# A five-pass graph kernel: three split tiles in half of the fifth pass's blocks, and transposes in the third

## What was changed

In the fifth pass, blocks whose `hi` part VectorE makes (every second squared block) get `SPLIT` = 3 split tiles instead of 2; the others keep 2. In the third pass the kept rows were multiplied with an eye and accumulated onto the product with `tall`; now they are transposed into the other half of the PSUM bank, and VectorE copies that half out, adds the two halves and then multiplies as before.

```diff
--- before.py
+++ after.py
@@ -244,6 +244,8 @@
             ph.tiles = SPLIT_TILES[v.s] if v.s > 1 or not v.paired else PAIRED_FIRST
             busy = any(name not in PE_STEPS for q in self.phases[max(ph.n - 1, 0):ph.n + 1] for _, name in q.steps)
             ph.hi_by_dve = ph.squared and (not busy if v.s <= 3 else squares % 2 == 1)
+            if v.s == 5 and ph.hi_by_dve:
+                ph.tiles = SPLIT
             if not v.whole:
                 counts["direct"] += 1
                 counts["hi_dve" if ph.hi_by_dve else "hi_act"] += 1
@@ -682,9 +684,11 @@
                     wait_turned_bank(w, "outer")
                     own = halves(r)
                     for k in range(TB):
-                        product(out[:, k * D:(k + 1) * D], tall[:, k * P:(k + 1) * P], wide[:, 1, :], k == 0)
+                        nc.tensor.matmul(out[:, k * D:(k + 1) * D], tall[:, k * P:(k + 1) * P], wide[:, 1, :],
+                                         start=True, stop=True)
                     for k in range(TB):
-                        last = product(out[:, k * D:(k + 1) * D], kept_rows(r)[:, k * P:(k + 1) * P], eye[own, own])
+                        last = nc.tensor.transpose(out[:, (TB + k) * D:(TB + k + 1) * D],
+                                                   kept_rows(r)[:, k * P:(k + 1) * P], eye[own, own])
                     last.then_inc(turned_outer, 1)
                 elif s == 4:
                     pe.wait_ge(lhs_dve[4], i + 1)
@@ -984,13 +988,15 @@
                     dve.wait_ge(*made(s + 1, r))
                     dve.sem_inc(turned_read, 1)
                 elif name == "outer":
-                    sums = t_bank(w, "outer")[:, 0:TB * D].rearrange("p (t c) -> p t c", t=TB)
+                    sums = t_bank(w, "outer").rearrange("p (a t c) -> p a t c", a=2, t=TB)
                     dve.wait_ge(turned_outer, i + 1)
                     pair = h[:, tiles(r), 2, :, :].bitcast(F32)
+                    nc.vector.tensor_scalar(xc[:, :, :], sums[:, 1, :, :], 1.0, None, ALU.mult)
                     link(nc.vector.tensor_tensor(y[:, 0:SPLIT, :], pair[:, :, :, 0], pair[:, :, :, 1], ALU.add))
-                    nc.vector.tensor_tensor(xc[:, 0:SPLIT, :], sums[:, 0:SPLIT, :], y[:, 0:SPLIT, :], ALU.mult)
-                    link(nc.vector.tensor_tensor(xc[:, SPLIT, :], sums[:, SPLIT, :], h_whole[:, r, 2, :, 0], ALU.mult))
+                    link(nc.vector.tensor_tensor(xc[:, :, :], sums[:, 0, :, :], xc[:, :, :], ALU.add))
                     dve.sem_inc(turned_read, 1)
+                    nc.vector.tensor_tensor(xc[:, 0:SPLIT, :], xc[:, 0:SPLIT, :], y[:, 0:SPLIT, :], ALU.mult)
+                    link(nc.vector.tensor_tensor(xc[:, SPLIT, :], xc[:, SPLIT, :], h_whole[:, r, 2, :, 0], ALU.mult))
                 elif name == "dots":
                     if i:
                         dve.wait_ge(x_done, n)
```

## What the kernel has to compute

```python
# adj is 8192 x 8192, x is 8192 x 64, all float32
h = jnp.maximum(_layernorm(x, axis=-1), 0.0)
x = x + _L0_gnn_ref(h, adj, L0_gnn_u)      # adj @ (h with dropout by u)
h = jnp.maximum(_layernorm(x, axis=-1), 0.0)
x = x + _L1_gnn_ref(h, adj, L1_gnn_W)      # relu(concat(h, adj @ h / degree) @ W.T)
h = jnp.maximum(_layernorm(x, axis=-1), 0.0)
x = x + _L2_gnn_ref(L2_gnn_t, h, adj)      # 1 - 0.1 h - 0.01 sum(h * (adj @ h))
h = jnp.maximum(_layernorm(x, axis=-1), 0.0)
x = x + _L3_gnn_ref(h, adj, adj, L3_gnn_W0, L3_gnn_b0, L3_gnn_W1, L3_gnn_b1, L3_gnn_W2, L3_gnn_b2)
# w = adj * adj (elementwise); three times: x = (w @ x) @ W.T + b
```

## Baseline

| | |
|---|---|
| time, median of 3 | 3188.77 us (3187.76 to 3192.62) |
| profiled execution, its time | 3193.35 us |
| profiled execution, its span | 3191.5 us |
| TensorE busy | 3149.0 us (99%) |
| VectorE busy | 2459.5 us (77%) |
| ScalarE busy | 2061.0 us (65%) |
| HBM read | 851.77 MB, 270 GB/s over the span |

### One profiled run, no edit

How to read it: one execution, slowest core, us unless ns; L and a number is a source line. 1 busy time by engine, 2 the same in 40 slices (tenths; PEclk the granted TensorE clock), 3 DMA queues, 4 the chain that set the end, 5 groups by cost and what they waited for, 6 DMA issues and landing times. The chain is left out here.

```text
span 3191.5 us, 32184 instructions
## 1 busy us (share of the span) xinstructions
PE 3149.0 (99%) x11297; PEld 2037.8 (64%) x11297; DVE 2459.5 (77%) x3146; ACT 2061.0 (65%) x1488; POOL 137.1 (4%) x183
## 2 busy tenths in 40 slices
PE   8999999999999999999999999999999999999999
PEld 4666665544466666666666666666666667655555
DVE  8777788888688888888877787888877777755554
ACT  2344432210178887777777777766768888888886
POOL 1000000000000000000011010100000000000000
PEclk9999999999999999999999999999999999999999
DMA  9898998888845555555545555555568899999996
GB/s 357 351 351 338 337 333 326 312 295 304 298 157 202 209 198 207 208 201 208 199 160 185 194 196 191 198 202 198 192 240 312 336 344 346 349 384 377 380 373 260
DMA packets 124079, 862.27 MB, mean 270 GB/s; under 512 B 15437, under 2 KB 15886, under 8 KB 21518
## 3 DMA queue, kind: packets, MB, share of 16 engines
q1 hardware_dynamic: 115200, 838.91, 70.1%
q0 software_dynamic: 6912, 18.88, 1.8%
q10 hardware_dynamic: 1806, 2.43, 0.2%
HBM read 851.77 MB, written 8.39 MB: 270 GB/s over the span
## 5 line engine op out<-in xcount | busy, mean ns | idle before, releaser
L888 DVE TENSOR_TENSOR lo<-adj,hi 128x1536 fp32r<-128x1536 f32 (+2 forms) x986 | 1591.2, 1618 | 539.1 <-ACT hi L767 517.3
L568 PE MATMUL ps<-hi,h 128*128 128x512 f32 (+1 forms) x4340 | 1549.0, 482 | 2.6 <-ACT hi L767 2.5
L767 ACT ACTIVATE hi<-adj 128x1536 fp32r<-128x1536 f32 (+2 forms) x735 | 1005.1, 1369 | 757.8 <-PE ps L568 611.5
L568 PEld LDWEIGHTS ps<-hi,h 128*128 128x128 f32 (+1 forms) x4340 | 820.2, 190 | 592.5 <-issue 460.2
L568 PE MATMUL ps<-adj,h_whole 128*128 128x512 f32 (+1 forms) x2112 | 1087.1, 597 | 1.9 <-DVE h L852 1.3
L760 ACT ACTIVATE adj<-adj 128x2048 f32<-128x2048 f32 x528 | 993.7, 1901 | 12.1 <-DMA adj<-adj_in 10.0
L568 PE MATMUL ps<-lo,h 128*128 128x512 f32 (+1 forms) x2690 | 789.6, 396 | 7.5 <-DVE lo L888 6.7
L568 PEld LDWEIGHTS ps<-lo,h 128*128 128x128 f32 (+1 forms) x2690 | 502.9, 188 | 142.6 <-DVE lo L888 26.3
L568 PEld LDWEIGHTS ps<-adj,h_whole 128*128 128x128 f32 (+1 forms) x2112 | 389.8, 190 | 217.3 <-issue 160.1
L568 PE MATMUL ps<-adj,h_raw 128*128 128x512 f32 x684 | 317.5, 595 | 14.7 <-DVE h L852 14.7
L881 DVE TENSOR_SCALAR hi<-adj 128x1536 fp32r<-128x1536 f32 (+1 forms) x251 | 227.6, 907 | 92.2 <-ACT adj L760 78.5
(11 more groups left out here) (89 smaller groups left out, 895.2 us busy)
## 6 DMA issues: line engine op xcount, KB each, us to landing
adj<-adj_in SPq DMA_DIRECT2D x800, 1024.0 KB, 4.9
x_s<-xb POOLq DMA_DIRECT2D x48, 128.0 KB, 2.6
xb<-x_s POOLq DMA_DIRECT2D x48, 128.0 KB, 3.9
xb<-x_in POOLq DMA_DIRECT2D x32, 128.0 KB, 5.2
u<-u_in ACTq DMA_DIRECT2D x8, 256.0 KB, 7.3
out<-xb POOLq DMA_DIRECT2D x16, 128.0 KB, 2.7
wide<-wide_in ACTq DMA_DIRECT2D x1, 128.0 KB
w<-w_in ACTq DMA_DIRECT2D x1, 64.0 KB
```

Source lines behind the costliest of these rows:

```text
L568: return nc.tensor.matmul(out, st, moving, start=start, stop=False, skip_group_check=True)
L767: nc.scalar.activation(hi[:, z % NH, 0:ph.tiles, :], adj[:, slot, 0:ph.tiles, :], ACT.Copy).then_inc(hi_act, 1)
L888: nc.vector.tensor_tensor(lo[:, z % NH, 0:ph.tiles, :], adj[:, slot, 0:ph.tiles, :], hi[:, z % NH, 0:ph.tiles, :].bitcast(F32), ALU.subtra ...
```

## Timing with the edit

The edit saved 0.82% of the run time.

The changed kernel took 3164.51 us (median of 4 runs, 3159.46 to 3165.39) against 3189.23 us of the kernel before in 4 runs (3187.76 to 3192.62): 24.7 us less, a ratio of 0.9918 with a 95% interval of 0.9901 to 0.9935. The profiled execution took 3163.99 us, its span was 3162.2 us.

The account below looks back on a forecast made before the run. TensorE and the DMA engines were taken as nearly exhausted together in the fifth pass, TensorE as the bound of the third. 3188.8 - 11 (fifth pass) - 7 (transposes) + 1 (VectorE) = about 3172 us, range 3161 to 3182.

Parts of the forecast that it names:

- TensorE's saving in the fifth pass: Fifth pass: a third split tile saves TensorE 0.38 us in each of 68 blocks, 26 us in all.
- The transfers take part of it: Fifth pass: blocks must arrive, so transfers set the pace before TensorE's whole 26 us can be had.
- How much they take: Fifth pass: transfers leave at most about 15 of 26 us; 10 to 12 counted, as 0.99 busy won't last.
- The cap of about 15 us: Fifth pass: about 147 MB take 387 us at 380 GB/s, 372 at 395, so at most about 15 us gained.
- The transposes, 7 us: Third pass: 64 transposes replace products with an eye on TensorE; up to 9 us come off, 7 counted.
- The microsecond for VectorE's longer chain: Third pass: VectorE's two added operations a row may make a low part late, giving back perhaps 1 us.
- The rival: Later slot release starves fifth-pass transfers, third-pass VectorE chain holds TensorE; gains eaten, about 3195 us; chance of slower 0.02.

## Afterwards

### Why the prediction was right, and where it was mis-sized

The kernel gained 24.7 us, 3164.5 against 3189.2; forecast were 17, a time of 3172 us with 3161 to 3182 as the range. The main cause of the gain is the third split tile of every second block in the fifth pass: with that alone the kernel took 3169.8 us against 3189.6, 19.8 us less. The rest is the transposes in the third pass: alone they gave 3179.7 us, 9.9 less, with an interval of 6 to 13.

**TensorE's saving in the fifth pass, 68 blocks at 0.38 us, 26 us: right.** Two blocks were to take 4.92 us instead of 5.30 and took 4.89. When the fifth pass's loads left out the fourth tile of each block, a quarter of the bytes, with every instruction of the engines in place, the pass ran 370.3 us instead of 396.2, 25.9 less.

**The transfers take part of it: right in kind.** Two runs show this. With the lighter loads the changed kernel fell by another 10 us, to 3154.2, while the kernel before with the same lighter loads stayed at 3189.1 against 3189.6. So before the change TensorE alone set the pace of this pass, and after it the transfers hold TensorE up. From 2900 to 3100 us TensorE is busy 196.3 of 200 us where it was busy in all of them, and ScalarE waits there 13.9 us for blocks to land; with the lighter load it waits 2.0 us and TensorE is busy in all 200 again. The 3.7 idle us understate the loss: 693 matmul records fall in this stretch, 722 with the lighter load.

**How much they take was too much: this is the first term that was mis-sized.** The prediction counted 10 to 12 us for this pass. It is 14.2 and 16.9 us shorter in two traces of the changed kernel, and 20.0 with the fifth pass's part alone. Two steps were off. The cap of about 15 us was the difference of two transfer times, 387 us at 380 GB/s and 372 at 395; but TensorE set the pace before, at 396.2 us for the pass, so 380 at 0.97 was what TensorE asked for. And 395 GB/s, the rate of the busiest 40 us, was lowered once more since the engines "won't stay at 0.99 throughout". They nearly do: with the fifth pass's part alone they were 0.99 busy on average and moved 398 GB/s from 2900 to 3100 us, and in the changed kernel 413 GB/s from 2840 to 2900 us. The Trainium skill, page Perfetto Trace Analysis, section Roofline, gives a core's 16 DMA engines about 435 GB/s together as the ceiling of a core that is active alone on trn2; an average of 398 GB/s here lies 9% under it, at a busy share of 0.99, and in this case the measured rate is the one to count with.

**The transposes, 7 us: the second term that was mis-sized, by 3.6.** A row's eight records with the eye held TensorE 1.04 us, the four transposes hold it 0.38; 16 rows make 10.6 us. The forecast came to up to 9 us by pricing the transposes by others of 128 columns (64 in 9.6 us), while these move 64 and take 7.3, and then counted 7 without a reason for the difference. The Trainium skill's advice for this (Perfetto Trace Analysis, section Transposes: use "transpose, as opposed to a standard matmul") is borne out by these numbers.

**The microsecond for VectorE's longer chain: about right.** With the same layout and the same two added operations but still with products by the eye, the kernel took 3189.3 us against 3188.5, a ratio of 1.0005 with an interval that holds 1. Its trace shows about 0.1 us more a row (377.4 us against 376.8 over five rows), 1 to 2 us in 16 rows by that estimate. Transposes less this cost gave 0.54 us a row (538.2 us against 542.5 over eight rows at full clock), 8.6 us in 16 rows by that estimate, where 7 less 1 was forecast.

**The rival, slots released later so that transfers starve, a held-up TensorE, 3195 us: there in kind, and small.** From 2900 to 3100 us the next load waited for VectorE's `lo` 65 times and 94.2 us in all, where it had been 18 times and 10.5 us. But the DMA engines stayed 0.98 busy, so nothing starved, and VectorE had the room, 145 of 200 us busy.

**What stays open:** the two parts alone sum to 29.7 us and the whole gave 24.7 in one set of runs and 27.1 in another. In the two traces of the whole the fifth pass is 14.2 and 16.9 us shorter, against 20.0 with its part alone, and the transfers ran at 389 and 394 GB/s against 398. Some of it is the granted clock: in the first of these traces it was at its lower level around 3092 us, and in both it fell near the end (0.67 from 3150 to 3160 us in the one, 0.83 from 3140 to 3150 us in the other), where with the part alone it was 1.00. The intervals allow that the rest is chance; whether the parts disturb each other a little isn't settled.

### What to carry to other kernels

When one engine is busy all the time, the rate of the transfers can be the rate that was asked for, as the 380 GB/s at 0.97 were here: estimate the cap from what the DMA engines move when they are never without work, and compare it with the time of the whole pass, not with the present time of the transfers. A lighter load that leaves every instruction in place tells which of the two sets the pace, and it needs its twin in the kernel before. Price a replaced small operation by the time from its first record to the next operation's first, in the shape it will have. To read a gain of a few microseconds from a trace, take it between equal points where the granted clock was 1.00 in both.

### What the runs showed that was not expected

The list of waits named VectorE's `lo` as what TensorE waited for in 200 us, 8.0 us of the weight loads and 3.7 of the products, and with lighter loads these waits were gone at the same work for VectorE: a releaser three steps (`hi`, the square, the transfer) behind the cause.

The granted clock can follow such short waits. In the first profile of the changed kernel TensorE was idle for 0.67 of 2 us, and from 3092 us the clock was at its lower level of 1.2 GHz; the transfers then fell away, and the issue of a load waited there up to 4.3 us for TensorE:

```profile
3088.00:3090.00 2.00, 1.33 (x9) 1.20 (x9) 1.13 (x2) 1.97 (x3) 0.00 (x0) 1.00 0.98 410
3090.00:3092.00 2.00, 2.00 (x14) 1.81 (x13) 1.48 (x2) 1.84 (x2) 0.00 (x0) 0.79 1.04 377
3092.00:3094.00 2.00, 2.00 (x3) 0.80 (x3) 1.97 (x3) 1.27 (x1) 0.00 (x0) 0.50 0.72 274
3094.00:3096.00 2.00, 2.00 (x7) 1.24 (x6) 0.32 (x1) 0.40 (x1) 1.08 (x2) 0.86 0.23 92
```

TensorE was idle as long, 0.83 us in 10, in the stretches from 3040 and from 3060 us, and no such fall came behind them; the trace with the fifth pass's part alone shows a clock of 1.00 in all of these stretches. In the kernel before it fell with TensorE busy in all of the 40 us:

```profile
1640.00:1660.00 20.00, 20.00 (x88) 13.92 (x87) 14.97 (x17) 16.82 (x13) 4.40 (x4) 1.00 0.50 179
1660.00:1680.00 20.00, 20.00 (x82) 14.46 (x81) 13.84 (x16) 15.17 (x12) 4.41 (x4) 0.91 0.49 170
```

What decides it stays open.
